# Two-layer graph network: one join stage per layer, layer-0 sums by quarters, a reordered mixer, and TensorE drains

**Profiler page.** One profiled execution on the slowest core, in us unless ns is written; L12 is line 12 of the kernel. 1 busy time (PEld: TensorE's weight loads), 2 busy tenths in 40 slices (PEclk: granted clock), 3 DMA queues, 4 the chain that ended last, 5 costly groups with the idle time before them and its releaser, 6 DMA issues. The chain is left out here.

```text
span 3668.8 us, 46561 instructions
## 1 busy us (share of the span) xinstructions
PE 2295.4 (63%) x14200; PEld 1693.0 (46%) x14200; DVE 1918.7 (52%) x4517; ACT 1384.9 (38%) x3055; POOL 1323.2 (36%) x1276
## 2 busy tenths in 40 slices
PE   3477646355579996664000386777760368999996
PEld 3352233354446664442000365555550346888874
DVE  5889824477511116896658567777744531111112
ACT  3359724465322112476000127777640112222221
POOL 0000005000077777777050067777706051000033
PEclk9799868676589996898555687888875589999998
DMA  1220021200032222311230236666622124545532
GB/s 57 75 98 0 6 48 34 100 1 0 4 70 76 43 42 57 94 36 7 88 127 2 62 88 217 196 215 202 196 82 72 60 55 161 182 180 186 196 103 75
DMA packets 166243, 329.47 MB, mean 90 GB/s; under 512 B 68140, under 2 KB 126812, under 8 KB 157940
## 3 DMA queue, kind: packets, MB, share of 16 engines
q0 software_dynamic: 66656, 153.23, 14.8%
q1 hardware_dynamic: 98944, 162.06, 13.3%
q10 hardware_dynamic: 520, 12.80, 0.8%
HBM read 220.15 MB, written 107.51 MB: 89 GB/s over the span
## 5 line engine op out<-in xcount | busy, mean ns | idle before, releaser
L1634 POOL DMA_INDIRECT ge_near<-gat_src,s_other x512 | 524.5, 1024 | 163.1 <-issue 163.1
L2622 POOL DMA_INDIRECT he_buf<-wh_dram,s_other x400 | 393.4, 984 | 122.5 <-issue 122.5
L177 PE MATMUL bank<-ident,XN 125*128 125x125 f32 x250 | 53.2, 339 | 442.9 <-DVE XN L276 400.9
L2270 ACT ACTIVATE x_hT<-bank,x_w 128x256 f32<-128x256 f32 x256 | 121.4, 474 | 370.8 <-PE bank L2247 370.8
L177 PEld LDWEIGHTS bank<-ident,XN 125*128 125x128 f32 x250 | 40.7, 189 | 452.4 <-DVE XN L276 402.6
L2730 ACT ACTIVATE he_buf<-he_buf,he_e 128x128 f32<-128x128 f32 x800 | 236.4, 387 | 2.5
L2256 PE MATMUL bank<-x_w,x_hT 128*128 128x256 f32 x1024 | 229.4, 382 | 6.9 <-ACT x_hT L2270 6.7
L2247 PE MATMUL bank<-x_xT,x_w 128*128 128x256 f32 x1024 | 227.8, 381 | 7.4 <-DMA x_w<-in_L_ffn_packed,x_rows 7.4
L1938 DVE TENSOR_TENSOR XN<-bank,arena 125x256 f32 (+1 forms) x100 | 42.5, 425 | 334.4 <-PE bank L1911 334.4
L367 POOL DMA_INDIRECT g_near<-xt_dram,g_idx x25 | 30.5, 1219 | 516.6 <-SPq L488 509.3
L2247 PEld LDWEIGHTS bank<-x_xT,x_w 128*128 128x128 f32 x1024 | 195.5, 191 | 34.4 <-issue 7.6
(11 more groups left out here) (667 smaller groups left out, 6027.2 us busy)
## 6 DMA issues: line engine op xcount, KB each, us to landing
he_result<-he_buf SPq DMA_DIRECT2D x25, 2080.0 KB, 7.8
XN<-s_a_dram SPq DMA_DIRECT2D x57, 512.0 KB
x_y<-XN SPq DMA_DIRECT2D x24, 500.0 KB
x_x<-zero SPq DMA_DIRECT2D x1, 8192.0 KB, 26.8
ge_near<-gat_src,s_other POOLq DMA_INDIRECT x512
x_xs<-x_x SPq DMA_DIRECT2D x32, 256.0 KB, 8.7
x_y<-x_ys SPq DMA_DIRECT2D x32, 256.0 KB
he_buf<-wh_dram,s_other POOLq DMA_INDIRECT x400, 2.9
```

What stands on the lines that cost most here:

```text
L177: last = pe.transpose(m.ps[j][:, k * P:(k + 1) * P], m.XN[:, bass.ds(t * D + k * 128, 128)], m.ident[:P, :P])
L1634: pool.indirect_dma_start(out=G[:, c, :], out_offset=None, in_=m.gat_src, in_offset=bass.IndirectOffsetOnAxis(ap=ed.other[:, c:c + 1], axis=0)
L2270: act.activation(hT[j][:, f, :], m.ps[f % 4][:, 0:TS], ACT.Gelu, bias=w[j][:, OB1 + f:OB1 + f + 1]).then_inc(acted, 1)
L2622: pool.indirect_dma_start(out=buf[j][:, c, 0:HF + H], out_offset=None, in_=m.wh_dram, in_offset=bass.IndirectOffsetOnAxis(ap=ed.other[:, t ...
```

**Old kernel.**

- median of the runs: 3677.37 us
- the profiled execution's own time: 3670.55 us
- its span: 3668.8 us
- mean granted TensorE clock: 0.812
- busy in the span: PE 2295.4, DVE 1918.7, ACT 1384.9, POOL 1323.2 us

**Task.**

```python
# layer 0 feed-forward: a small graph attention (65536 edges + self loops, 4 heads x 4) gives the gates
e = leaky_relu(a_src[src] + a_dst[dst], 0.2)
ee = exp(e - segment_max(e, dst)[dst])
alpha = ee / (segment_sum(ee, dst)[dst] + 1e-16)
agg = segment_sum(h[src] * alpha, dst) + b_gat             # -> layernorm -> mean over heads -> top 2 -> gates
out = sum(g[e] * (gelu(x @ W1[e] + b1[e]) @ W2[e] + b2[e]) for e in range(4))
# layer 1: x = x + gnn(xn) + mix(xn)
Wh = xn @ W_w + W_b                                        # 50000 edges, 2 heads x 128
agg = segment_sum(alpha * Wh[dst], src);  gnn = where(deg > 0, agg, Wh)
q, k = phi(xn @ Wq + bq), phi(xn @ Wk + bk);  v = xn @ Wv + bv
z = 1 / (q . k_sum + 1e-6);  y = layernorm(xn + (q @ kv * z) @ Wo + bo) * g1 + s1
mix = layernorm(y + relu(y @ W1 + b1) @ W2 + b2) * g2 + s2
```

**Modification.**

- `carry_rows` and `merge_nodes` become one stage, `join_nodes`. The carry rows stay on the chip: for each tile PE multiplies them with a 0/1 matrix `pick` (128 lines x 125 nodes) that DVE builds by comparison, so the carry gathers, the store of the carry row and its wait go. POOL gathers only the 25 rows of last edges, with no buffer to wait for. Layer 0 joins all 25 tiles at once with wide instructions; layer 1 in five groups, straight into X.
- Layer 0's sums are done in quarters of 128 columns in the gathers' stage: quarters 0 and 1 before the sort of layer 1's edges, quarters 2 and 3 after it. Each quarter's result is stored as it is done. The experts' outputs are reloaded by SP at points in that stage, the last in a small block that waits for all four stores.
- `Gnn1Nodes` loads two tables of node bounds and one more bias row, and adds Wh for nodes without edges and the mixer's last bias (on POOL) to X, so that the last block of layer 1 goes.
- The mixer: the division is done per node and head (a reciprocal of 125x16 numbers) and spread by PE through a product with the identity; ACT copies the values from PSUM; the second norm takes fewer instructions; the copy of a block's last sums goes; logits of both blocks of a chunk come before the first block's sums, and POOL's gather waits in addition for the sums of three blocks before.
- In `Experts0.tensor` and in the PE part of `sums_and_mix1`, a `pe.drain()` after each group raises the semaphore in place of the last matmul.

```diff
-def carry_rows(m, tag, ed, H, F, last, table, beside=None):
+def join_nodes(m, tag, ed, sp_, H, F, GT, last, result, r_stored, add_nodes, own_e=None, early=None, late=None):
+            @block.gpsimd
+                pool.wait_ge(idx_ready, 1)
+                if r_stored is not None:
+                    pool.wait_ge(*r_stored)
+                for t in range(NT):
+                    pool.indirect_dma_start(out=ends[t // GT][:, t % GT, :], out_offset=None, in_=result,
+                                            in_offset=bass.IndirectOffsetOnAxis(ap=end_i[:, t:t + 1], axis=0)
+                                            ).then_inc(rows[t // GT], 16)
...
+                for t in range(NT):
+                    dve.tensor_scalar(pick[:, t, :], node[:, :], less[:, t:t + 1], final[:, :], ALU.is_equal, ALU.mult)
...
+                pe.wait_ge(row_ready, 1)
+                    pe.matmul(m.ps[bank][:P, lo:lo + W + 1], pick[:, t, :], row[:, :], start=True, stop=True
+                              ).then_inc(carried, 1)
@@ gat_edges
                     ex.store(sp)
+                    keep(0)
+                    keep(1)
                     s1.sync(sp)
+                    sp.wait_ge(s1.negated, 1)
+                    ex.reload(sp, 1)
+                    ex.reload(sp, 2)
+                    sp.wait_ge(sorted1, 1)
+                    ex.reload(sp, 3)
+                    keep(2)
+                    keep(3)
...
                     s.spread(dve)
+                    logits(0)
+                    logits(1)
+                    sums(0)
+                    sums(1)
                     dve.wait_ge(ex.freed, 4 * (NCH + 1))
                     s1.vector(dve)
+                    dve.drain().then_inc(sorted1, 1)
+                    logits(2)
+                    logits(3)
+                    sums(2)
+                    sums(3)
...
+                sp.wait_ge(r_stored, 64)
+                ex.reload(sp, 0)
+        join_nodes(m, "gj", ed, spread, H, F, NT, last, result, (r_stored, 64), add_nodes, own_e,
@@ Experts0.tensor
-                last.then_inc(self.up, 1)
+                pe.drain().then_inc(self.up, 1)
...
-                last.then_inc(self.down, 1)
+                pe.drain().then_inc(self.down, 1)
@@ Gnn1Nodes.load
+        self.shift_loads(sp, self.shift[:, :], io["L1_mix_ln2_b"].partition_broadcast(P))
+            for i in range(2):
+                self.bound_loads(sp, self.bound_i[:, i, :], nodes_of(self.starts, i))
@@ Gnn1Nodes.after
+            dve.scalar_tensor_tensor(x, self.row[j][:, 0:D], self.none[:, t:t + 1], x, ALU.mult, ALU.add)
@@ sums_and_mix1
                         pool.wait_ge(stored[j], 16 * (t // R))
+                        pool.wait_ge(summed, t - R + 2)
...
+                for c in range(LAST + 1):
+                    reciprocals(c)
                     logits(t)
+                    attention(c)
+                    if c < LAST:
+                        logits(t + 1)
+                    sums(t)
+                    first_variance(c)
+                    if c < LAST:
+                        sums(t + 1)
+                    first_norm(c)
+                    if c:
+                        second_variance(c - 1)
+                    if c >= 2:
+                        second_norm(c - 2)
```

More of the change, by code:

```diff
@@ L1411, in _ @@
                 act.activation(wt[:, :, :], a[:, :, :], ACT.Exp).then_inc(expd, 1)
-                if beside is not None:
-                    beside(act)
+                for g in range(NG):
+                    act.wait_ge(logits_ready, g + 1)
+                    for x in (me, mc) + ((ws,) if own_e is not None else ()):
+                        act.activation(x[:, :, :], x[:, :, :], ACT.Exp)
+                    act.drain().then_inc(weights, 1)
             @block.tensor
             def _(pe):
+                pe.matmul(m.ps[7][0:127, 0:1], m.ident[:, 1:128], ed.key[:, 0:1], start=True, stop=True)
                 pe.wait_ge(dg_ready, 1)
@@ L1720, in reload @@
[L1720 to L1736 removed]
+                    weights(2)
@@ L2353, in load @@
         self.loads(sp, self.bias[:, 0:D], io["L1_gnn_W_b"].partition_broadcast(128))
+        self.shift_loads(sp, self.shift[:, :], io["L1_mix_ln2_b"].partition_broadcast(P))
+        with self.m.nc.allow_non_contiguous_dma(reason="one word per node"):
+            for i in range(2):
+                self.bound_loads(sp, self.bound_i[:, i, :], nodes_of(self.starts, i))
         for i in range(2):
@@ L2454 @@
+        join_nodes(m, "hj", ed, spread, H, F, 5, last, result, None, add_nodes)
 class Mix1:
@@ L2669, in output @@
                         for k in range(K2):
-                            done = pe.matmul(out, oT[:, k, j * P:(j + 1) * P], x.wo[:, k, :], start=False, stop=k == K2 - 1)
-                    done.then_inc(S["o_made2"], 1)
+                            pe.matmul(out, oT[:, k, j * P:(j + 1) * P], x.wo[:, k, :], start=False, stop=k == K2 - 1)
+                    pe.drain().then_inc(S["o_made2"], 1)
                 def turn(c):
@@ L2741, in queries, with keep_values, move @@
                     act.activation(ql[:, :, 0:w], ql[:, :, 0:w], ACT.Exp, scale=-1.0).then_inc(S["q_phi"], 1)
-                def hidden(c):
+                def keep_values(c):
+                    w = width(c)
+                    act.wait_ge(S["v_made"], c + 1)
+                    for o in range(K2):
+                        done = act.copy(oT[:, o, 0:w], two(m.ps[2], w)[:, o, :])
+                    done.then_inc(S["v_kept"], 1)
+                def move(c):
                     w = width(c)
```

682 lines of the change are left out of this document (358 added, 324 removed).

**After the run.** Change in run time: -2.3%.

The changed kernel takes 3593.93 us, the median of four runs (3590.49 to 3596.11), beside 3678.4 us of the kernel before: ratio 0.977, 95% interval 0.9752 to 0.9788. A later run of the same kernel gave 3590.41 us, ratio 0.9777 (0.9755 to 0.9799). The forecast was 3560 us in a range of 3495 to 3615, which holds the result; the gain is 84 us, and 117 were forecast.

The account below looks back on a forecast made before the run. Bounds: PE in the experts, DVE in the sort, POOL's gathers in the mixer, chains of small steps in the merges. Terms -9.3 - 98.6 + 64 + 7 - 10 - 69 = -116 us gave 3555, median 3560, range 3495 to 3615.

Parts of the forecast that it names:

- Layer-0 sums: Layer 0's sums by quarters around the sort, up to the join's start: a gain of 9.3 us.
- the one that I named: Two quarters ahead of the sort delay its end by 36.5 us, letting POOL's gathers finish; the 28 us wait goes.
- Join of layer 0: Layer 0's join stage: 56 us for 154.7, set by 25 gathers in a row; gain 98.6 us.
- Experts' drains: Layer 0's experts: 212 drains on PE, the bound engine, at 0.30 us each; a cost of 64 us.
- ln2: Second layer norm's stage: bounds tables delay loads 4 us, stored rows 2.5, POOL's additions run beside; +7, bounds 4 and 14.
- Mixer: Layer 1's mixer: POOL's gathers keep the loop's pace, only the tail gains; 10 us, bounds 0 and 20.
- rival B: Mixer's loop: PE's cycle with drains and waits leaves POOL's cover, +34 us, total 3594; chance 0.12.
- Join of layer 1: Layer 1's join: 75 us in five groups of 11 us; gain 69 us, bounds 55 and 78.
- A: Experts: drains cost next to nothing, up to 0.1 us each; total 3509; chance 0.26.
- D: Experts: a drain stops PE for over a microsecond, 1.1 us, total 3730; slower beyond 0.85 us each; chance 0.03.
- C: Layer 0's sort: start and end pay more for stores and reloads on SP's queue, +25 us, total 3585; chance 0.08.
- My forecast's case: Whole kernel: all terms as booked, 3560 us, own range 3535 to 3590; chance 0.50.

Follow-up runs that it names:

- pool_late: The changed kernel with POOL's five additions in ln2 moved behind DVE's rows, each waiting for the five rows DVE has made: 3583.3 us, ratio 0.9766.
- mix_free: The changed kernel with only the drains of layer 1's mixer undone: 3580.99 us, ratio 0.9751.
- last_quarter_alone: all_three with the order after the sort changed to logits 2, sums 2, logits 3, sums 3: 3472.41 us, ratio 0.9459.
- late_quarters: The changed kernel without the experts' drains, with quarters 0 and 1 and their stores moved behind the sort: 3492.34 us, ratio 0.9522.
- all_three: The changed kernel without drains in experts and mixer, bounds tables loaded last, X's additions on DVE after its rows: 3471.97 us, ratio 0.9457.

**Why the prediction was right, and where it missed.**

**Layer-0 sums (-9.3).** Measured -9.0, and this with two errors that cancel. A quarter took 16.9 us before the sort and 17.7 after it, for 16.5; the sort's loads were 4.4 us later than before, for 3.5; from the last sum to the join it was 5.7 us, for 9. That the two came out even is luck. That POOL's wait would go was right, but its cover was not the one that I named. With the drains POOL's last gather began 82 to 116 us before quarter 3 took it up (seven profiles), and without them the quarters were enough in the median wherever they stood. One sum of mine was wrong too: at 1.43 us a gather the extra 36 us are 25 gathers, not 29, still more than the 18 that were short.

**Join of layer 0 (-98.6).** 52.1 us for 56. The 25 gathers in a row and their landing set the end, as forecast: the last row was there after 41.2 us, for 44, since it landed 2.8 us after its gather began, where I had added 4.3 to the end of the series, and the steps behind it took 10.9 us, for 12. But the carry and its products ended after 33.9 us, where I had 25; the error cost nothing, because 7 us of cover were left.

**Experts' drains (+64).** This is the term that was mis-sized most, by 27 us. The mechanism was right as far as the runs can show it: PE stands between each two groups, and with the early semaphore it stands as long. The price was taken from one row, the 0.42 us between a first group and the steady pitch of the output groups, less 0.1 us for the hand-over, and used for all 212. For the output groups that was near, 0.35 us measured. The hidden groups of 500 columns, for which I read no row, paid 0.48. The mean, 90.4 us for 212 or 0.43 us, is the row's 0.42 by chance. The Trainium skill's constant of 166 ns (TensorE: Matmul & The Clock Gate, "Part 2: What happens when you issue a matmul") would have made it 35 us. It is a latency of one matmul, and the traces show beside it a weight load that waits as well: gaps of 0.48 us between blocks of loads.

**ln2 (+7).** It was 20.4, beyond my upper bound of 14. Loads: I took 4 us, between 2 and 11; it is 7.3. I had the row for it, a load behind such a pair that was delayed, and did not use it in full. "POOL's five additions run beside" was wrong: they cost 12.3 us (91.2 to 78.9 with the additions on DVE), since DVE stands while POOL adds, and nothing was booked for it. Stored rows: I booked 2.5 us for a longer pitch; it is nothing, the 25 stores run over 31.2 us in both traces, because DVE's added step fills the time that it used to wait for their landing.

No row that I had read of before shows this contention, for POOL had no arithmetic beside DVE in that stage. The Trainium skill (SBUF — State Buffer, "Who interferes with whom") has the rule that I should have weighed: the two share one pair of ports; a vector instruction in its two-port mode contends with GpSimd for it, and so does one with two inputs from SBUF with a GpSimd instruction that reads SBUF; the one that comes second stands until the other is done. The traces agree: a normalisation's longest instance was 2.96 us, beside POOL's 2.98, and DVE's addition of a bias to a row out of a PSUM bank kept its 0.43 us beside the same additions in pool_late.

**Mixer (-10).** -11.6, of which 5.4 up to the last gather (a gather took 974 ns for 984) and 6.2 in the tail. The loop is POOL's as before, so rival B falls: PE went from 356 us busy to 395 in about the same stretch, and taking its drains out changed the time from first to last gather by less than 0.5 us.

**Join of layer 1 (-69).** -67.9; 77.7 us for 75. The steps were right: five groups of 10.8 us, for 11.

**Rivals.** A, free drains, and D, drains beyond 0.85 us, fall by the 0.43. C fell too: the sort's loads waited 4.4 us more at its start, and the 5.7 us behind the last sum are less than the 9 that I had booked. My forecast's case was the one that came, with drains at the upper end of their own range.

**Sum.** From -116 to -80: drains +27, ln2 +13, the join of layer 0 -4, the rest -1.

**What to carry to other kernels.**

A drain on a TensorE that is the bound is not a signal but a hole (0.35 us behind one kind of group here, 0.48 behind another), so it needs a row for each kind of group; in the mixer's loop, where another engine set the pace, the same drains cost nothing that could be told. Before arithmetic is put on GpSimd "beside" VectorE, ask which of VectorE's instructions move data within SBUF at that moment; VectorE did the same additions in half the time in a gap of its own. And when a cost lands on the bound engine, look for a wait behind it that it covers: of 92 us here, 27 came back as a shorter wait.

**What the runs showed of the hardware.**

- A load queued behind a table of one word per node pays twice here. It is issued late (7.26 us for the two tables) and its own issue is slow: four attention loads took 5.39 us behind the tables and 1.76 ahead of them.
- POOL's end is the least steady thing in this kernel, and single gathers make most of the spread. The 512th gather began between 1732.0 and 1769.0 us in the eight profiles with drains in the experts, and at 1744.1, 1751.3, 1756.4 and 1763.5 in the four of the new kernel without. Most gathers take 0.94 us, but beside the sort one or two took 6.3 to 30.0 us. DVE's 32 scans of the sort stand as one unbroken block of 30.3 us, and in nine profiles the last of these long gathers began inside it and ended 0.8 us after it, whether it had begun 5 us before the block's end or 17. In mix_free and pool_late, the two that ended at 1769, a gather of 30 us lay over the block of two-input operations ahead of the scans and again ended where DVE first paused; in last_quarter_alone, the earliest of the four, no gather of over 3 us lay in either. These are coincidences in time, in every one of these profiles, and no run was made to test them. A pause of 12.6 to 12.9 us before one gather, in mix_free, pool_late and late_quarters, has no cause in the traces. The spread is why a cover of a few microseconds holds in one execution and not in the next. From all_three:

```profile
1495.57 30.28 DVE L1021 TENSOR_TENSOR_SCAN arena<-ones,XT,arena 128x400 f32<-128x400 f32 x32
1509.04 17.62 POOL L1645 DMA_INDIRECT ge_near<-gat_src,s_other  x1 [0.30 <-issue]
```
